# Ten moves in the order of an fp32 LSTM-and-GNN kernel: batch 7's aggregate into the last round, two banks there, the tail's norms, statistics and adjacency steps

**Trace summary.** One profiled execution on the slowest core, in us unless ns is written; L12 is line 12 of the kernel. 1 busy time (PEld: TensorE's weight loads), 2 busy tenths in 40 slices (PEclk: granted clock), 3 DMA queues, 4 the chain that ended last, 5 costly groups with the idle time before them and its releaser, 6 DMA issues.

```text
span 534.5 us, 8015 instructions
## 1 busy us (share of the span) xinstructions
PE 505.3 (95%) x2712; PEld 430.0 (80%) x2712; DVE 411.1 (77%) x951; ACT 350.6 (66%) x675; POOL 185.8 (35%) x299
## 2 busy tenths in 40 slices
PE   6999998899999999999999999999898999899994
PEld 5688777888978899899877898998687998675474
DVE  4688789879769887696589886865977887966875
ACT  3646767666677676666685775757757776357944
POOL 4503044323203653343009541510552432337320
PEclk9999999999999999999999999999999999899999
DMA  7403000000011112020210210012900000600007
GB/s 242 115 20 100 0 1 20 21 0 21 21 39 41 59 40 80 1 80 2 78 61 23 76 59 2 9 52 73 361 21 20 21 2 20 237 0 0 1 20 296
DMA packets 17597, 31.21 MB, mean 58 GB/s; under 512 B 1514, under 2 KB 6292, under 8 KB 17428
## 3 DMA queue, kind: packets, MB, share of 16 engines
q1 hardware_dynamic: 16564, 30.17, 16.7%
q10 hardware_dynamic: 992, 0.52, 0.3%
HBM read 19.16 MB, written 11.53 MB: 57 GB/s over the span
## 4 chain that ended last, share of the span: by engine, by line
PE 46%; issue 17%; DVE 17%; ACT 7%; POOL 6%; POOLq 3%; DVEq 1%; DMA 1%; ACTq 0%
PE gate_ps L1202 9%; PE gate_ps L1198 8%; PE gate_ps L1199 8%; POOL x_pre L421 4%; PE pre_ps L1202 4%; PE pre_ps L1199 4%; PE pre_ps L1198 4%; PE post_ps L1198 3%; PE post_ps L1202 2%; PE post_ps L1199 2%; POOLq L419 2%; ACT gate L719 2%; DVE cell L1023 2%; ACT gate L729 2%; DVE cell L1043 1%
## 5 line engine op out<-in xcount | busy, mean ns | idle before, releaser
L719 ACT ACTIVATE gate<-gate_ps,gate_bias 128x256 f32<-128x256 f32 (+2 forms) x312 | 163.4, 563 | 38.2 <-PE gate_ps L1202 36.8
L1198 PE MATMUL gate_ps<-by_class_hi,wih_hi 128*128 128x256 f32 (+2 forms) x264 | 85.2, 323 | 2.7 <-DVE by_class_hi L1045 2.2
L1202 PE MATMUL gate_ps<-by_class_lo,wih_hi 128*128 128x256 f32 (+2 forms) x264 | 84.8, 321 | 1.9 <-POOL by_class_lo L451 1.8
L1199 PE MATMUL gate_ps<-by_class_hi,wih_lo 128*128 128x256 f32 (+2 forms) x264 | 84.3, 319 | 0.0
L451 POOL TENSOR_TENSOR by_class_lo<-h,by_class_hi 128x256 fp32r<-128x256 f32 (+1 forms) x40 | 34.9, 873 | 128.3 <-ACT by_class_hi L727 128.3
L729 ACT ACTIVATE gate<-cell 128x512 f32<-128x512 f32 (+2 forms) x88 | 45.4, 516 | 43.1 <-DVE cell L1016 23.5
L1198 PE MATMUL gate_ps<-hstep_hi,whh_hi 128*128 128x256 f32 (+2 forms) x192 | 60.4, 315 | 2.2 <-DVE hstep_hi L1037 2.2
L1202 PE MATMUL gate_ps<-hstep_lo,whh_hi 128*128 128x256 f32 (+2 forms) x192 | 60.5, 315 | 0.0
L1199 PE MATMUL gate_ps<-hstep_hi,whh_lo 128*128 128x256 f32 (+2 forms) x192 | 60.0, 312 | 0.0
L1198 PEld LDWEIGHTS gate_ps<-by_class_hi,wih_hi 128*128 128x128 f32 x264 | 50.2, 190 | 7.3 <-DVE by_class_hi L1045 2.7
L1202 PEld LDWEIGHTS gate_ps<-by_class_lo,wih_hi 128*128 128x128 f32 x264 | 50.3, 191 | 5.8 <-POOL by_class_lo L451 2.5
(11 more groups left out here) (312 smaller groups left out, 1270.4 us busy)
## 6 DMA issues: line engine op xcount, KB each, us to landing
x_pre<-in_x SPq DMA_DIRECT2D x16, 256.0 KB, 2.8
x<-in_x SPq DMA_DIRECT2D x16, 256.0 KB, 2.6
z_spill<-z_ring SPq DMA_DIRECT2D x8, 512.0 KB, 2.9
z_back<-z_spill SPq DMA_DIRECT2D x8, 512.0 KB, 6.7
x_spill<-x SPq DMA_DIRECT2D x12, 256.0 KB, 2.0
x_back<-x_spill SPq DMA_DIRECT2D x1, 3072.0 KB, 11.3
out<-x_back SPq DMA_DIRECT2D x11, 256.0 KB, 2.4
x<-in_adj SPq DMA_DIRECT2D x1, 1024.0 KB, 5.2
```

Source lines behind the costliest of these rows:

```text
L719: nc.scalar.activation(gate[:, tile_of(g), gt, 0:size], gate_ps[k % GATE_BANKS][:, 0:size], ACT.Tanh if gt == G_GATE else ACT.Sigmoid, bia ...
L1198: nc.tensor.matmul(ps, w[0], m[0], start=start, stop=False)
L1199: nc.tensor.matmul(ps, w[1], m[0], start=False, stop=False)
L1202: return nc.tensor.matmul(ps, w[0], m[1], start=False, stop=stop)
```

**Timings so far.**

| | before |
|---|---|
| median of three runs | 536.61 us (536.36 to 539.48) |
| the profiled execution, its own time | 536.65 us |
| its span in the trace | 534.5 us |
| TensorE busy | 505.3 us (95%) |
| VectorE, ScalarE, GpSimd busy | 411.1, 350.6, 185.8 us |
| chain that ended last, by engine | PE 46%, issue 17%, DVE 17%, ACT 7%, POOL 6% |

**Task.**

```python
def lstm_last(Wih, Whh, bih, bhh, xs):            # xs [N, p, H], gates i, f, g, o
    def step(carry, x_t):
        h, c = carry
        i, f, gg, o = split(x_t @ Wih.T + h @ Whh.T + bih + bhh, 4)
        c = sigmoid(f) * c + sigmoid(i) * tanh(gg)
        return (sigmoid(o) * tanh(c), c)
...
def L0_gnn(x, adj, ...):
    h = relu(einsum('ts,bsh->bth', adj, x @ Wg0 + bg0))
    h = relu(einsum('ts,bsh->bth', adj, h @ Wg1 + bg1))
    for p in range(1, 5):                          # every p-th token takes the last state
        nw = T // p
        wins = h[:, :nw * p].reshape(B * nw, p, H)
        h = h.at[:, arange(nw) * p + p - 1].set(lstm_last(W[p - 1], wins))
    return h
...
def L1_gnn(features, A, W1, b1, g1, be1, W2, b2, g2, be2):
    A_norm = A + eye(n)
    deg = A_norm.sum(0) + A_norm.sum(1) - diagonal(A_norm)
    A_hat = A_norm * rsqrt(deg)[:, None] * rsqrt(deg)[None, :]
    x = einsum('nm,bmd->bnd', A_hat, features)
    h = relu(batchnorm(x @ W1.T + b1, g1, be1))
    return batchnorm(h @ W2.T + b2, g2, be2)
...
x = x + L0_gnn(relu(layernorm(x)), adj, ...)
x = x + L1_gnn(relu(layernorm(x)), adj, ...)
```

**Modification.** Batch 7's aggregate and hidden layer leave the end of the third round for slots 4 to 6 of the last one; batches 8 to 10 come behind it, in slots of their own, with two PSUM banks in turn instead of one, and batch 10's hidden layer goes into the tail. In the tail the residual sum of batch 12 goes into the last slot, the order of the norms, aggregates and hidden layers is another, and eight products that nobody reads stand before batch 12's aggregate. The first batch norm's last statistics are read from PSUM; its bias is taken into the scale step, no longer into the hidden layer's eviction. GpSimd takes two whole batches of that stage from ScalarE, and VectorE one batch of the second norm. In the rounds, the residual sums of batches 0 to 7 go between a slot's cell and its tanh, the steps of the normalized adjacency are spread over more slots, some statistics and pre units move by a slot, and ScalarE's copy of the even tokens goes first in a round's first slot. At the start batch 1 is loaded ahead of the adjacency. Semaphores, bank choices, the spilling of batch 7's hidden layer, the bias step and the lower half of the tail's queues are cut from the diff.

```diff
-BUSY_FOR_ADJ, BUSY_FOR_BN1, BUSY_FOR_BN2 = 11, 20, 16
+BUSY_FOR_ADJ, BUSY_FOR_BN1, BUSY_FOR_BN2, BUSY_FOR_NORM = 11, 20, 16, 8
...
+DVE_Y = 1
...
+POOL_WHOLE = (9, 13)
+ACT_WHOLE = tuple(k for k in WHOLE if k not in POOL_WHOLE)
...
+POOL_BATCHES = (4, 6, 8, 10, 9, 12, 14, 15, 13)
...
-PRE_POS = {"stats": (-5, 4, 7, 13), "norm": (-2, 6, 10, 16),
-           AGG0: (0, 8, 13, 18), LIN0: (1, 10, 14, 19), LIN1: (2, 11, 15, 20), AGG1: (4, 12, 17, 21)}
+PRE_POS = {"stats": (-5, 4, 6, 12), "norm": (-2, 6, 10, 16),
+           AGG0: (0, 8, 13, 18), LIN0: (1, 10, 15, 19), LIN1: (2, 11, 16, 20), AGG1: (4, 12, 17, 21)}
 POST_POS = {"turn": (0, 1, 2, 3), "agg": (6, 9, 14, 19), "hid0": (7, 10, 16, 20), "hid1": (8, 11, 17, 21),
             "norm": (5, 7, 12, 17), "stats": (3, 5, 9, 15)}
+CARRIED = BATCHES - 2 * PER_ROUND - 1
+LAST_POS = {"agg": {CARRIED: 4, CARRIED + 1: 7, CARRIED + 2: 10, CARRIED + 3: 14},
+            "hid0": {CARRIED: 5, CARRIED + 1: 8, CARRIED + 2: 11, CARRIED + 3: 16},
+            "hid1": {CARRIED: 6, CARRIED + 1: 9, CARRIED + 2: 12, CARRIED + 3: 17}}
+
+
+def post_slot(kind, n):
+
+    if n in LAST_POS.get(kind, {}):
+        return len(ORDER) * (ROUNDS - 1) + LAST_POS[kind][n]
+    return len(ORDER) * (n // PER_ROUND + 1) + POST_POS[kind][n % PER_ROUND]
+
+
...
 IN_NEXT_TURN = range(LAST_TURNED, LATE - 1)
+IN_OWN_TURN = range(LAST_TURNED)
 POST_AFTER = [[(kind, n) for kind, spots in POST_POS.items() for n in range(LATE)
-               if (n < LEFT or kind in ("turn", "stats", "norm")) and len(ORDER) * (n // PER_ROUND + 1) + spots[n % PER_ROUND] == slot] for slot in range(N_SLOTS)]
+               if (n < LEFT - (kind in ("hid0", "hid1")) or kind in ("turn", "stats", "norm")) and post_slot(kind, n) == slot] for slot in range(N_SLOTS)]
...
-DINV_DIAG, DINV_ROWS = 2, 4
-HAT_FROM = 5
+DINV_DIAG, DINV_ROWS = 2, 5
+HAT_BETWEEN = (6, 7, 10, 11, 12, 13, 16, 17, 18, 19, 20, 21)
+HAT_BEHIND = (6, 7, 12, 13)
+HAT_SLOTS = sorted(HAT_BETWEEN + HAT_BEHIND)
...
+        def post_bank(kind, n):
+
+            unit = 3 * (n - CARRIED) + ("agg", "hid0", "hid1").index(kind)
+            return pre_ps if unit > 0 and unit % 2 else post_ps
 
...
+        PROLOGUE = ([("stats", 0), ("stats", 1), ("bank", 0), ("norm", 0), ("bank", 1), ("bank", 2), ("bank", 3),
                      ("norm", 1), ("stats", 2), (AGG0, 0), ("rows", 0), ("bank", 4), ("rows", 1), (AGG0, 1), (LIN0, 0),
...
             pool.wait_ge(bn1_ready, 1)
-            for k, b in enumerate(END_ORDER):
+            for k in POOL_BATCHES:
+                b = END_ORDER[k]
                 if b < SPILLED:
                     pool.wait_ge(z_in[b], 16)
+                if b == BATCHES - 1:
+                    pool.wait_ge(z_ready, 2 * BATCHES)
                 for half in range(HALVES):
+                    zz = z_end(b)[:, half * T:(half + 1) * T]
                     if (k, half) in POOL_HALVES:
-                        zz = z_end(b)[:, half * T:(half + 1) * T]
                         nc.gpsimd.tensor_scalar(zz, zz, bn1[:, 4, half:half + 1], bn1[:, 5, half:half + 1],
                                                 ALU.mult, ALU.add).then_inc(t_pool, 1)
+                    elif k in POOL_WHOLE:
+                        nc.gpsimd.tensor_scalar(zz, zz, bn1[:, 4, half:half + 1], bn1[:, 5, half:half + 1],
+                                                ALU.mult, ALU.add).then_inc(whole_t, 1)
+                        pool.wait_ge(whole_t, HALVES * POOL_WHOLE.index(k) + half + 1)
+                        nc.gpsimd.tensor_scalar(zz, zz, 0.0, None, ALU.max).then_inc(whole_pool, 1)
...
         def _(sp):
             sp.dma_start(x_pre[:, 0, :], x_rows[0]).then_inc(xpre_in[0], 16)
+            sp.dma_start(x_pre[:, 1, :], x_rows[1]).then_inc(xpre_in[1], 16)
...
                 act.wait_ge(hid_mm, 2 * n + half + 1)
                 if half == 0 and PER_ROUND <= n < LATE:
                     act.wait_ge(z_out[n % PER_ROUND], 16 * (n // PER_ROUND))
-                nc.scalar.activation(z_new(n)[:, half * T:(half + 1) * T], ps[:, :], ACT.Identity,
-                                     bias=vec[:, V_B1 + half:V_B1 + half + 1]).then_inc(z_ready, 1)
+                if n == BATCHES - 1:
+                    act.wait_ge(z_stats, 2 * n + half + 1)
+                nc.scalar.activation(z_new(n)[:, half * T:(half + 1) * T], ps[:, :], ACT.Copy).then_inc(z_ready, 1)
...
+                copies_even = TURNS[slot][2] == 1 and slot not in POOL_EVEN
+                if copies_even and slot % len(ORDER) == 0:
+                    even_tokens(slot)
                 for splits in (True, False):
-                    if not splits and TURNS[slot][2] == 1 and slot not in POOL_EVEN:
+                    if not splits and copies_even and slot % len(ORDER) > 0:
                         even_tokens(slot)
...
 
-            agg_out(LEFT, AGG_PS[LEFT], 1)
+            agg_out(LEFT, AGG_PS[LEFT], 0)
+            tail_hid(LEFT - 1)
             tail_norm(LATE)
+            tail_norm(LATE + 1)
+            agg_out(LATE, AGG_PS[LATE], 1)
             tail_hid(LEFT)
-            tail_norm(LATE + 1)
-            agg_out(LATE, AGG_PS[LATE], 0)
             tail_norm(LATE + 2)
...
             def hid_stats(n, half):
-                dve.wait_ge(z_ready, 2 * n + half + 1)
-                nc.vector.bn_stats(stats1[:, half, n, :], z_new(n)[:, half * T:(half + 1) * T]).then_inc(z_stats, 1)
+                if n == BATCHES - 1:
+                    dve.wait_ge(hid_mm, 2 * n + half + 1)
+                    src = HID_PS[n][half][:, :]
+                else:
+                    dve.wait_ge(z_ready, 2 * n + half + 1)
+                    src = z_new(n)[:, half * T:(half + 1) * T]
+                nc.vector.bn_stats(stats1[:, half, n, :], src).then_inc(z_stats, 1)
...
+                for kind, n in POST_AFTER[g]:
+                    if kind == "turn" and n in IN_OWN_TURN:
+                        turned(n, turn_ps(n))
...
                     stats_of(g - 1)
-                if HAT_FROM <= g < HAT_FROM + 4 * CHUNKS:
-                    hat_step((g - HAT_FROM) // 4, (g - HAT_FROM) % 4)
+                if g == N_TURNS - 1:
+                    turned(LATE, TURN_PS[LATE])
+                if g in HAT_BETWEEN:
+                    hat_step(*divmod(HAT_SLOTS.index(g), CHUNKS))
...
-                    if kind == "turn" and n not in IN_NEXT_TURN:
+                    if kind == "turn" and n not in IN_NEXT_TURN and n not in IN_OWN_TURN:
...
                 hat_steps(slot)
+                if slot in HAT_BEHIND:
+                    hat_step(*divmod(HAT_SLOTS.index(slot) + 1, CHUNKS))
 
...
 
-            turned(LATE, TURN_PS[LATE])
             stats_post(LATE)
             turned(LATE + 1, TURN_PS[LATE + 1])
             stats_post(LATE + 1)
-            agg_out(LEFT, AGG_PS[LEFT], 1)
             tail_y_of(LATE)
             turned(LATE + 2, TURN_PS[LATE + 2])
             tail_norm(LATE)
             tail_y_of(LATE + 1)
+            agg_out(LEFT, AGG_PS[LEFT], 0)
             stats_post(LATE + 2)
             tail_norm(LATE + 1)
             turned(LATE + 3, TURN_PS[LATE + 3])
             stats_post(LATE + 3)
-            agg_out(LATE, AGG_PS[LATE], 0)
+            agg_out(LATE, AGG_PS[LATE], 1)
+            tail_hid(LEFT - 1)
             tail_norm(LATE + 2)
-            agg_out(LATE + 1, AGG_PS[LATE + 1], 1)
+            agg_out(LATE + 1, AGG_PS[LATE + 1], 0)
...
+            first = z_end(END_ORDER[DVE_Y])
+            nc.vector.tensor_scalar(first[:, T:2 * T], first[:, 0:T], bn2[:, 4, 0:1], bn2[:, 5, 0:1],
+                                    ALU.mult, ALU.add).then_inc(y_dve, 1)
...
+                        elif n == LAST_TURNED:
+                            pe.wait_ge(z_ready, 2 * CARRIED)
...
                 for kind, n in POST_AFTER[slot]:
                     if kind == "agg":
-                        if n % PER_ROUND == 0:
+                        if n == CARRIED:
+                            pe.wait_ge(x1_ready, LATE - 1)
+                        elif n > CARRIED:
+                            pe.wait_ge(z_ready, 2 * n - 1)
+                        elif n % PER_ROUND == 0:
                             pe.wait_ge(x1_ready, n + PER_ROUND)
                         else:
                             pe.wait_ge(z_ready, 2 * n)
-                        agg_mms(n, post_ps, 1)
+                        agg_mms(n, post_bank(kind, n), 1)
                     elif kind == "hid0":
                         pe.wait_ge(agg_lo, n + 1)
-                        hid_mms(0, post_ps, 1)
+                        if n == CARRIED:
+                            pe.wait_ge(x1_ready, LATE)
+                        elif n > CARRIED:
+                            pe.wait_ge(z_ready, 2 * n)
+                        hid_mms(0, post_bank(kind, n), 1)
                     elif kind == "hid1":
-                        pe.wait_ge(z_ready, 2 * n + 1)
-                        hid_mms(1, post_ps, 1)
+                        if n < CARRIED:
```

(110 more changed lines are left out.)

**Outcome.** Faster: a run takes 1.0% less time than it did.

The changed kernel takes 531.44 us (530.02 to 532.27) against 536.63 us before, a ratio of 0.9898 with a 95% interval of 0.9878 to 0.9919: 5.2 us faster. Measured again later, beside one of the experiments, the same kernel took 530.15 us (528.42 to 532.81), ratio 0.9879 (0.9853 to 0.9905). The profiled execution took 531.53 us, its span is 529.6 us.

The account below looks back on a forecast made before the run. TensorE was taken to bound the kernel where its work is dense, hops from engine to engine elsewhere. Terms summed to 9.2 us; 8 were taken off, as some would meet the next wait: 528.5 us, range 522 to 534.

Parts of the forecast that it names:

- batch 7's move: Third round's end to last round's start: 4.1 us of products fill 3.9 us lost there; 3.5 us gained.
- the time lost to the low clock: Last round's start: granted clock of 0.76 over 7.00 us, counted as 1.7 us lost.
- The first round: First round's dip: eases by about 1 us with the steps of the normalized adjacency spread.
- The first batch norm's stage: ScalarE heads the chain; two of its batches, passes of 1.51 us each, go to GpSimd: 1.5 us gained.
- The tail: Waits for batch 12's norm: earlier residual sum, filler products, last statistics from PSUM; 2 us gained, an estimate.
- its idle products: Tail: filler products should spare most of a second fall of the clock; within the tail's 2 us.
- Batch 10's hidden layer in the tail: Six products, 1.4 us, leave the last round for a 2.29 us wait in the tail; half gained, 0.7 us.
- The residual sums under the tanh: Residual sums that go under the tanh: perhaps 0.5 us gained.

Follow-up runs that it names:

- the order mended: Changed kernel with the first half of batch 7's hidden layer one slot later in the last round (slot 6 instead of 5): 527.56 us, ratio 0.9838.

**Why the prediction was right in the sum and wrong in most of its terms.**

**The outcome.** 536.63 became 531.44 us, 5.2 us faster, where 8 us were forecast (528.5, range 522 to 534). The terms were added up to 9.2 us. The largest, 3.5 us for batch 7, brought nothing that the times show, the first round lost 2.3 us where 1 us of gain was counted, and small gains that were not forecast made up for much of it. That the sum came out inside the range is in part luck.

**The main cause of the shortfall: batch 7's move, forecast at 3.5 us, brought -0.4 to 1.2 us.** The step that failed is that 4.1 us of products, put into the last round's start, would fill the 2.2 us of idle time and keep the clock up. In the traces the third round's end did become 4.2 us shorter, and slots 0 to 6 of the last round gave 2.8 us back. With batch 7 back in the third round, and batches 8 to 10 back in their old slots, the kernel took 530.41 us, no more than the 531.44 and 530.15 us that it took with the move in two measurements; from the third round's slot 19 to the last round's end its trace gained 2.7 us on the kernel before, and the traces with the move 2.3 us with a fall of the clock there and 3.9 without. The products do not all fit the gap, because they wait themselves: the aggregate 0.99 us for a residual sum, the hidden layer 1.88 us for the aggregate's low part, and slot 6's gate products, ready by then, stand behind it in TensorE's queue. With the first half of the hidden layer one slot later the kernel took 527.56 us, that wait of 1.88 us was gone, and the same stretch gained 5.6 us. The intervals of the ratios (0.9799 to 0.9877 against 0.9878 to 0.9919 and, measured again, 0.9853 to 0.9905) overlap or all but touch, so the traces carry this more than the times. The Trainium skill, "TensorE: Matmul & The Clock Gate", "Step-by-step: what each phase is for", says that only weight loads are pulled ahead and products stay in program order; the trace agrees, with slot 6's products held for 1.88 us by one that was not theirs.

**The clock is half of that, and whether it falls differs between executions of one kernel.** Between the state products of slots 5 and 6 lie 8.74 us in the trace with a low clock (3.4 us at 1.2 GHz in place of 2.4), 7.10 us in a second trace of the very same kernel, with the same wait of 1.9 us and no low clock, and 6.09 us with the order mended. So the low clock cost 1.6 us and the order 1.0 there, 1.7 over the whole stretch. The single runs agree: the two runs of the changed kernel with the highest granted clock (0.997 and 0.996 over the run) took 528.4 and 528.6 us, and the two with the order mended at 0.998 took 526.6 and 526.7. The prediction counted the time lost to the low clock as time that the move would win back. The Trainium skill, "TensorE: Matmul & The Clock Gate", "What's actually happening", says that the clock's monitor is not tied to the kernel's start, so that runs of one kernel differ; these two traces agree.

**The first round, forecast 1 us faster, became 2.3 us slower.** The prediction looked at VectorE (11.22 of 12 us busy) and not at GpSimd's queue. Statistics one slot earlier put a layer norm ahead of the split of the states there, TensorE waited 2.40 us for it, and the clock fell. In the trace of the kernel with batch 7 put back, whose first round is the same, TensorE waited 2.39 us, the clock stayed up and the loss was 0.8 us, so about 1.5 us are the clock's. With the statistics put back behind slot 7 the loss between slots 1 and 14 went from 1.4 to 0.4 us, with a low clock in both, so the statistics cost about 1 us. A further 1.0 us is lost behind slot 14 in all the traces with the change; its cause stays open, and the steps of the normalized adjacency, from which the gain was forecast, were not tried alone.

**The first batch norm's stage, forecast at 1.5 us, brought nothing (0.2 us longer).** ScalarE, busy 15.14 of 16 us in the stage's first half, headed the chain for the first 9.4 us of the stage. But the batches handed to GpSimd are the tenth and fourteenth, whose passes ScalarE did at 498.57 and 505.47 us, when the chain had gone over to TensorE's products and VectorE's statistics. In the second half ScalarE was busy only 9.11 of 14 us before the change (7.83 after), TensorE 13.52 (13.43 after). The work that was taken away was not on the chain.

**The tail, forecast at 2 us, brought 1.2;** without its idle products it gained 1.1, with TensorE 1.9 us more idle and the clock up. So the idle products gave nothing. What the fall of the clock there had cost before the change, and which of the other moves in the tail brought the gain, no run tells apart.

**Terms that were right or too small.** Batch 10's hidden layer in the tail, forecast at 0.7 us net: the last round gained 1.2 us where it was; what the tail paid for it was not measured alone. The residual sums under the tanh: 0.4 and 0.6 us over slots 0 to 3 of the second and third round, 1.0 against 0.5 (not tried alone). Not forecast at all: 1.2 us at the start, where batch 1 is loaded first and TensorE waits 0.81 us for the adjacency (not tried alone); 0.7 us in the output; 1.1 us more in the second and third rounds up to slot 19, where the moved statistics and pre units were not told apart; and 1.5 us from two PSUM banks in the last round, seen with batch 7 put back, where a wait of 1.38 us for an eviction is gone.

By stretches, the 4.9 us between the two traces are about 1.2 at the start, 2.0 in the second and third rounds up to slot 19, 2.3 from there to the last round's end (without batch 7's move 2.7), 1.2 in the tail and 0.7 in the output, less 2.3 in the first round and 0.2 in the first batch norm's stage.

**What to carry to other kernels.**

Before work is put into a gap, look up what that work itself waits for at its new place, and what stands behind it in the queue: work that is ready late moves the gap instead of filling it. A busy share holds for its window only; look up whether the very instructions that are taken away stand on the chain that ended last. When one operation is moved ahead on a helper engine, look at which small operation now stands behind it.

**What was not expected of the hardware.**

The granted clock fell for 3.4 us at or after idle times of 1.9 to 2.4 us, and not always. With the wait of 1.9 us at the last round's start it fell in three of the four traces that have this wait; the one without a fall and one of the three are of the very same kernel. With the wait of 2.4 us in the first round it fell in five of six traces, and stayed up in the kernel with batch 7 put back. In the tail without idle products it stayed up behind a wait of 2.11 us (one trace). A fall cost 1.6 us in the last round and about 1.5 us in the first. That is enough to spread one kernel's times: in the second measurement the changed kernel took 528.42 us in the run with the highest granted clock (0.997) and 532.81 in the one with the lowest (0.986), which hides changes of 1 us.
